# A recommender tower with picked and gathered embeddings: from looped to unrolled code, nine picked tables, another embedding layout

### What is the reference?

```python
e = stack([tbl_0[ids[:, 0]], ..., tbl_25[ids[:, 25]]], axis=1)          # (2048, 26, 128) float32
combined = concatenate([dense[:, None, :], e], axis=1)                  # (2048, 27, 128)
pairs = einsum('bfd,bgd->bfg', combined, combined)[:, IU0, IU1]         # (2048, 351)
h = concatenate([dense, pairs, dense], axis=1)                          # (2048, 607)
h = maximum(h @ W_top1 + b_top1, 0.0)                                   # 512 wide
h = maximum(h @ W_top2 + b_top2, 0.0)                                   # 256 wide
y = h @ W_top3                                                          # (2048, 1)
```

### Which lines change?

All loops are unrolled, so that every engine runs straight-line code. TensorE and ScalarE walk one common list of items (`schedule()`), in which the units of a tile are spread over its other items by matmul columns. Tables 1 and 6 go from the gathered to the picked ones: nine picked and 17 gathered, with 44 instead of 34 picks a chunk. The picked tables are padded to 128 partitions. The gathered rows go through a ring of five units in place of two whole tiles. `emb` keeps three tiles in place of four and is laid out group, feature, member instead of group, member, feature, so that ScalarE writes runs of four numbers (16 bytes). The indices come in two loads, the ScalarE queue starts only two loads at the beginning, and the results are stored by SyncE. The last two tiles use the same three-product fp32r path as the chunks, with 128 columns.

```diff
-TILE, CHUNK_TILES, LAP_TILES = P, 2, 4
+TILE, CHUNK_TILES = P, 2
-TURNS = [([8, 9], 8), ([10, 13], 8), ([19, 21], 8), ([0], 10)]
+TURNS = [([8, 9], 8), ([10, 13], 8), ([19, 21], 8), ([0, 1], 10), ([6], 10)]
-UNIT = 4
+UNIT_SIZES = [4, 4, 3, 3, 3]
+ROW_SLOTS = 5
+EMB_SLOTS = 3
+ODD_PICKS = 10
...
-def events(t, j, u):
-    cuts = (FIRST_CUTS if t == 0 else SECOND_CUTS if t == 1 else LAST_CUTS if t == TILES - 1
-            else LATER_CUTS[j])
...
+def filler(t):
+    gram = [("gram", t - 1, b) for b in range(GRAM_BATCHES)] if t else []
+    if t == 0:
+        return [("pick", 0, n) for n in range(PICKS)]
+    if t % 2:
+        c = (t + 1) // 2
+        first = ODD_PICKS if t > 1 else 2 * ODD_PICKS
+        picks = [("pick", c, n) for n in range(first)] if c < CHUNKS else []
+        mlp = [("mlp", (t - 3) // 2, m) for m in MLP_ITEMS] if t > 1 else []
+        if t == TILES - 1:
+            return gram + mlp + [("mlp", LAST_Q, m) for m in MLP_ITEMS]
+        return picks[:2] + gram + merge(mlp, picks[2:])
+    c = t // 2
+    first = ODD_PICKS if t > 2 else 2 * ODD_PICKS
+    picks = [("pick", c, n) for n in range(first, PICKS)]
+    return picks[:2] + gram + picks[2:]
...
+def schedule():
+    out = []
+    for t in range(TILES):
+        items = filler(t)
+        total = sum(columns(x) for x in items)
+        done, u = 0, 0
+        for x in items:
+            out.append(x)
+            done += columns(x)
+            while u < NU - 1 and done * UNIT_END[-1] >= total * UNIT_END[u]:
+                out.append(("unit", t, u))
+                u += 1
+        out += [("unit", t, v) for v in range(u, NU)]
...
-        rows = sb("rows", [P, 2, len(GATHERED), DIM])
-        emb = sb("emb", [P, LAP_TILES, GROUPS, MEMBERS, FEATURES])
+        rows = sb("rows", [P, ROW_SLOTS, 4, DIM])
+        emb = sb("emb", [P, EMB_SLOTS, GROUPS, FEATURES, MEMBERS])
...
-                    if not early(lap, j, 2):
-                        pool.wait_ge(unit_ready, NU * (number(lap, j) - 2) + u + 1)
+                    if n >= ROW_SLOTS:
+                        pool.wait_ge(unit_ready, n - ROW_SLOTS + 1)
...
-            with pe.Fori(1, LAPS) as lap:
-                steps(emit, lap - 1, [3])
-                steps(emit, lap, range(3))
+            for kind, *which in events:
...
-            with dve.Fori(2, CHUNKS) as c:
+            for c in range(2, CHUNKS):
+                split_pairs(c - 2)
                 build_one_hots(c)
-                split_pairs(c - 2)
```

More of the change, by code:

```diff
@@ L51 @@
 PART_KINDS = sorted(set(PARTS_OF.values()))
-RING = 3
 PART_AT = {f: sum(PARTS_OF[g] for g in PICKED[:n]) for n, f in enumerate(PICKED)}
 ALL_PARTS = sum(PARTS_OF[f] for f in PICKED)
+RING = 3
+UNIT_SIZES = [4, 4, 3, 3, 3]
+NU = len(UNIT_SIZES)
+UNIT_END = [sum(UNIT_SIZES[:u + 1]) for u in range(NU)]
+UNITS = [GATHERED[UNIT_END[u] - UNIT_SIZES[u]:UNIT_END[u]] for u in range(NU)]
+ROW_SLOTS = 5
+PLACE = {f: 1 + n for n, f in enumerate(GATHERED + PICKED)}
+EMB_SLOTS = 3
 SHIFTS = (FEATURES - 1) // 2
@@ L68 @@
 MLP_ITEMS = [(acc, k) for acc in range(ACCS) for k in range(LAST_K[acc] + 1)]
[L76 to L85, removed]
+SPANS = [(c * CHUNK, CHUNK) for c in range(CHUNKS - 1)] + [((TILES - 2 + j) * TILE, TILE) for j in range(2)]
+LAST_Q = len(SPANS) - 2
+SCRATCH_DMAS = 2 * MEMBERS
+ODD_PICKS = 10
 def merge(*lists):
@@ L113, in steps @@
[L113 to L135, removed]
@@ L138, in build, with columns @@
-def build(nc, ids, picked_ids, x_t, tables, w_pairs, w_dense_a, w_dense_b, b1, w2, b2, w3, eye, row_of, out):
-    ids_t = ids.rearrange("(t p) f -> t p f", p=P)
+def columns(event):
+    kind, which = event[0], event[1:]
+    if kind == "gram":
+        return 4 * BATCH_GROUPS * GROUP_COLS
+    if kind == "pick":
+        return 2 * len(TURNS[PICK_ITEMS[which[1]][0]][0]) * CHUNK
+    q, (acc, k) = which
+    return (3 if acc < H1_TILES and k > 0 else 4) * SPANS[q][1]
+def filler(t):
[14 more added lines that the diff above has]
+    return picks[:2] + gram + picks[2:]
@@ new lines, in schedule @@
+def schedule():
[11 more added lines that the diff above has]
+        out += [("unit", t, v) for v in range(u, NU)]
+    out += [("gram", TILES - 1, b) for b in range(GRAM_BATCHES)]
+    out += [("mlp", LAST_Q + 1, m) for m in MLP_ITEMS]
+    return out
@@ L207, in build @@
[L207 to L215, removed]
@@ L216, in build @@
-        last_y = [emb_2[0:1, CHUNK_TILES * hidden_at + j * TILE:CHUNK_TILES * hidden_at + (j + 1) * TILE]
-                  for j in range(CHUNK_TILES)]
+        y_row = h1[0:1, 0, :]
+        gram_flat = gram[:].rearrange("r s g q -> r (s g q)")
+        tile_cols = MEMBERS * FEATURES * GROUPS
+        last_gram = [gram_flat[:, j * tile_cols:(j + 1) * tile_cols].rearrange(
+            "r (s g q) -> r s g q", s=MEMBERS, g=FEATURES) for j in range(2)]
+        spare = emb[:, EMB_SLOTS - 1].rearrange("d q f s -> d (q f s)")
@@ new lines, in build @@
+        raw_tables, raw_at = [], {0: 0, 1: 0}
+        for f in PICKED:
+            home, n = (spare, 1) if f in TURNS[3][0] else (gram_flat, 0)
+            at = raw_at[n] if f not in TURNS[4][0] else 0
+            raw_tables.append(home[:, at:at + PARTS_OF[f] * DIM])
+            raw_at[n] = at + PARTS_OF[f] * DIM
+        wp_at = sum(PARTS_OF[f] for f in PICKED[:2]) * DIM
+        raw_wp = gram_flat[0:PAIR_ROWS, wp_at:wp_at + PAIR_TILES * HID1].rearrange("r (k n) -> r k n", k=PAIR_TILES)
+        wxb_at = sum(PARTS_OF[f] for f in PICKED[:6]) * DIM
@@ L222, in build @@
         turn_ps = [pb(f"turn_ps{i}") for i in range(2)]
[L224 to L227, removed]
+        index_in = [sem(f"index_in{i}") for i in range(2)]
+        ids_in = [sem(f"ids_in{k}") for k in range(NT)]
         table_in = [sem(f"table_in{n}") for n in range(len(PICKED))]
@@ L229, in build @@
         high_split, low_split = sem("high_split"), sem("low_split")
-        weights_in, row_in, eye_in = sem("weights_in"), sem("row_in"), sem("eye_in")
-        dense_summed = sem("dense_summed")
-        x_placed = sem("x_placed")
+        row_in, eye_in, wp_in, weights_in = sem("row_in"), sem("eye_in"), sem("wp_in"), sem("weights_in")
+        wp_high, wp_split, dense_summed = sem("wp_high"), sem("wp_split"), sem("dense_summed")
+        x_in, x_placed = [sem(f"x_in{i}") for i in range(2)], sem("x_placed")
@@ L239, in build @@
[L239 to L256, removed]
@@ L264, in table_half, with emb_place, turn_tables, landed @@
             return halves[:, half, at:at + PARTS_OF[PICKED[n]] * DIM]
-        def early(lap, j, tiles):
-            return isinstance(lap, int) and number(lap, j) < tiles
+        def emb_place(t, place, n):
+            return emb[:, t % EMB_SLOTS, :, place:place + n, :].rearrange("d q f s -> d f q s")
+        def turn_tables(turn):
+            n0 = PICKED.index(TURNS[turn][0][0])
+            return n0, n0 + len(TURNS[turn][0])
+        def landed(n):
+            return 16 * sum(UNIT_SIZES[m % NU] for m in range(n % ROW_SLOTS, n + 1, ROW_SLOTS))
         block = ctx.enter_context(nc.Block())
@@ new lines, in write_gram, with read_pairs @@
+            def write_gram(own, to):
+                for s in range(MEMBERS):
+                    sp.dma_start(to[0:FEATURES, :, s], own[s:GROUP_COLS:MEMBERS, s]).then_inc(scratch_out, 16)
+                    sp.dma_start(to[FEATURES:FEATURES + SHIFTS, WRAP_F:, s],
+                                 own[s:MEMBERS * SHIFTS:MEMBERS, s, WRAP_F:]).then_inc(scratch_out, 16)
+            def read_pairs(of, groups, col):
+                n = MEMBERS * groups
+                row = FEATURES * n
+                for k in range(PAIR_TILES):
+                    first = of[1 + PAIR_F * k, PAIR_F * k, 0, :]
+                    src = bass.AP(tensor=first.tensor, offset=first.offset,
+                                  ap=[[row, SHIFTS], [row + n, PAIR_F], [1, n]])
+                    sp.dma_start(raw_pairs[:, k, col:col + n], src
+                                 ).then_inc(pairs_in[k], 16)
@@ L360, in bounce_tile @@
                         sp.wait_ge(pairs_in[k], 16 * CHUNKS)
-                row = FEATURES * TILE
-                for k in range(PAIR_TILES):
-                    first = last_scratch[j, 1 + PAIR_F * k, PAIR_F * k, 0, :]
-                    src = bass.AP(tensor=first.tensor, offset=first.offset,
-                                  ap=[[row, SHIFTS], [row + TILE, PAIR_F], [1, TILE]])
-                    sp.dma_start(last_pairs[:, k, j * TILE:(j + 1) * TILE], src).then_inc(pairs_in[k], 16)
-            load_index(0, 0)
@@ L396, in _, with store @@
-            bounce(CHUNKS - 2, 0)
-            load_last()
-            for j in range(CHUNK_TILES):
-                bounce_tile(j)
+                read_pairs(last_scratch[j], GROUPS, j * TILE)
+            def store(q):
+                at, n = SPANS[q]
+                sp.wait_ge(mlp_taken, ACCS * (q + 1))
+                sp.dma_start(out[0:1, at:at + n], y_row[:, 0:n]).then_inc(y_out, 16)
```

(171 more changed lines are left out.)

457 lines of the change are left out of this document (131 added, 326 removed).

### What does the profiler show before the change?

One profiled execution on the slowest core, in us unless ns is written; L12 is line 12 of the kernel. 1 busy time (PEld: TensorE's weight loads), 2 busy tenths in 40 slices (PEclk: granted clock), 3 DMA queues, 4 the chain that ended last, 5 costly groups with the idle time before them and its releaser, 6 DMA issues.

```text
span 575.7 us, 8279 instructions
## 1 busy us (share of the span) xinstructions
PE 406.1 (71%) x2808; PEld 366.2 (64%) x2808; DVE 145.0 (25%) x324; ACT 207.6 (36%) x359; POOL 297.6 (52%) x308
## 2 busy tenths in 40 slices
PE   0031577875497759877679869876679769898797
PEld 0031477764397647776479757775579657797686
DVE  0011763510243005410244005410234005400100
ACT  0022252434034423443225423443225423476333
POOL 6775655656563665667355655667435665600000
PEclk9985787965787998998778888998769888999799
DMA  5544414142521415251421515251422415103520
GB/s 98 144 158 141 135 48 100 42 75 71 139 57 34 95 47 136 53 108 47 96 71 42 94 46 134 53 108 46 100 64 47 97 41 135 50 9 74 116 46 14
DMA packets 61692, 46.19 MB, mean 80 GB/s; under 512 B 41956, under 2 KB 55317, under 8 KB 61674
## 3 DMA queue, kind: packets, MB, share of 16 engines
q0 software_dynamic: 9728, 19.94, 16.8%
q1 hardware_dynamic: 50734, 24.21, 16.4%
q10 hardware_dynamic: 1212, 1.79, 1.1%
HBM read 38.55 MB, written 7.36 MB: 80 GB/s over the span
## 4 chain that ended last, share of the span: by engine, by line
PE 59%; issue 14%; another core or an unknown queue 13%; SPq 8%; DMA 2%; ACT 2%; DVE 2%; ACTq 0%
PE turn_ps L503 22%; PE gram_ps L483 16%; PE mlp_ps L537 13%; PE unit_ps L465 6%; SPq L372 4%; DVE one_hot L738 1%; DMA picked_ids_sb<-picked_ids 1%; PE turn_ps L567 1%; SPq L281 1%; PE gram_ps L567 1%; SPq L301 1%; SPq L313 1%; ACT gram L631 1%; DMA gram_scratch<-gram 1%
## 5 line engine op out<-in xcount | busy, mean ns | idle before, releaser
L414 POOL DMA_INDIRECT rows<-tbl,index x304 | 297.4, 978 | 206.9 <-issue 81.7
L503 PE MATMUL turn_ps<-one_hot,halves 125*128 125x256 f32 x928 | 172.5, 331 | 80.3 <-DVE one_hot L738 37.4
L738 DVE TENSOR_SCALAR one_hot<-picked_ids_sb,row_sb 125x512 fp32r<-125x512 int32 (+1 forms) x272 | 119.7, 467 | 342.8 <-PE turn_ps L503 162.7
L503 PEld LDWEIGHTS turn_ps<-one_hot,halves 125*128 125x128 f32 x928 | 143.2, 224 | 96.7 <-issue 56.9
L483 PE MATMUL gram_ps<-emb 128*108 128x108 f32 x1024 | 130.1, 275 | 19.1 <-issue 14.4
L483 PEld LDWEIGHTS gram_ps<-emb 128*108 128x108 f32 x1024 | 122.6, 190 | 23.8 <-issue 16.3
L620 ACT COPY emb<-unit_ps 128x512 f32<-128x512 f32 (+1 forms) x80 | 86.3, 1081 | 83.1 <-remote 48.3
L631 ACT COPY gram<-gram_ps 108x432 f32<-108x432 f32 x112 | 60.0, 538 | 143.5 <-remote 75.4
L465 PE MATMUL unit_ps<-eye_sb,rows 128*128 128x128 f32 x304 | 53.5, 301 | 25.1 <-DMA eye_sb<-eye 24.5
L537 PE MATMUL mlp_ps<-h,w_sb 128*128 128x256 f32 (+1 forms) x140 | 44.0, 434 | 33.6 <-ACT h L663 30.5
L465 PEld LDWEIGHTS unit_ps<-eye_sb,rows 128*128 128x128 f32 x304 | 41.2, 156 | 30.7 <-DMA eye_sb<-eye 24.5
(11 more groups left out here) (28 smaller groups left out, 69.2 us busy)
## 6 DMA issues: line engine op xcount, KB each, us to landing
picked_ids_sb<-picked_ids SPq DMA_DIRECT2D x24, 250.0 KB
gram_scratch<-gram SPq DMA_DIRECT2D x28, 182.2 KB
rows<-tbl,index POOLq DMA_INDIRECT x304
emb<-tbl SPq DMA_DIRECT2D x6, 500.0 KB
pairs<-gram_scratch SPq DMA_DIRECT2D x21, 117.0 KB
gram_scratch<-gram SPq DMA_DIRECT2D x28, 42.2 KB
x_tile<-x_t SPq DMA_DIRECT2D x16, 64.0 KB
picked_ids_sb<-picked_ids SPq DMA_DIRECT2D x8, 125.0 KB
```

Of the source, the lines that this page charges most:

```text
L414: nc.gpsimd.indirect_dma_start(out=rows[:, i, PLACE[f] - 1, :], out_offset=None, in_=tables[f], in_offset=bass.IndirectOffsetOnAxis(ap=ind ...
L503: last = nc.tensor.matmul(turn_ps[turn % 2][:, a * CHUNK:(a + 1) * CHUNK], halves[:, half, at:at + DIM], one_hot[:, n % RING, a * CHUNK:(a ...
L738: nc.vector.tensor_scalar(one_hot[:, n % RING, 0:(n1 - n0) * CHUNK], picked_ids_sb[:, n0:n1, :].rearrange("p a m -> p (a m)"), row_sb[:, k ...
```

### How long did it take before?

| what | before |
|---|---|
| time, median of 3 runs | 444.0 us (442.37 to 444.86) |
| span of the profiled execution | 575.7 us |
| instructions | 8279 |
| PE (TensorE matmul) busy | 406.1 us, 71%, 2808 instructions |
| ScalarE busy | 207.6 us, 36% |
| GpSimd busy | 297.6 us, 52% |
| VectorE busy | 145.0 us, 25% |
| mean granted TensorE clock | 0.855 of full speed |
| chain of work that ended last | PE 59%, issue 14%, another core or an unknown queue 13%, the SyncE queue 8% |

### What did the forecast say?

TensorE was taken as the bound: 90 us start plus 388 us for records, 478 us profiled, 369 us unprofiled if dense. Without density gained, 444 - 29 + 33 = 448 us; somewhat over half that distance gave 408 us, range 378 to 440.

### What happened to the run time?

New time over old: 1.146, so slower.

| kernel | time, median (range) | ratio to before, 95% interval |
|---|---|---|
| before | 444.4 us (442.4 to 445.1) | |
| after | 508.9 us (506.8 to 509.6) | 1.146 (1.142 to 1.150) |

The change makes the kernel 64.5 us slower. The profiled execution of the kernel after spans 506.9 us, as long as its timed runs; that of before spans 575.7 us against 444. The two spans can't be compared, and a profile of before that can be is among the experiments.

The account below looks back on a forecast made before the run.

Parts of the forecast that it names:

- The breaks of 7 to 8.5 us: One per chunk in the looped profile, no engine named; taken for loop back edges, about 38 us profiled, 29 us scaled.
- half of its gaps: TensorE's idle time: somewhat over half the distance from 448 us to the always-dense 369 us was expected to be gained.
- The rate of 7.6 matmul records per us: TensorE's dense rate, 304 records in 40 us at clock 1.00, against 628 in 120 us in the steady stretch.
- The sum: Whole kernel: 90 us start plus 388 us for some 2950 matmul records, 478 us profiled, 369 us unprofiled if always dense.
- Gathers, copies and ring: GpSimd loses 32 of 304 gathers, 31 us busy; ScalarE's 1081 ns copies shorten; the five-unit ring might couple GpSimd tighter.
- The added picks: Ten more picks a chunk on TensorE, 320 matmuls, 38 us; 32 dropped transposes give back some 5 us.
- The common order: One item order for TensorE and ScalarE, expected to act on TensorE's gaps; no size of its own given.
- The way to the other side: Strongest case for a slower kernel, about 460 us; slower by over 0.5% was given a chance of 0.13.
- code loading: In the slower case, the breaks come from loading instructions, which straight-line code has as well, so unrolling doesn't remove them.
- unpaid picks: In the slower case, the added TensorE picks, 38 us, stay without a gain from removed breaks to cover them.

### Why was the prediction wrong?

The time was forecast at 408 us, faster; it came to 508.9 us, 64.5 us slower than before. The main cause is the new item order: at the start of each of seven chunks it asks for picks whose ids are still being loaded, and TensorE stands still for 5.4 to 10 us, 45.8 us in all, and then runs at the lower clock for a while. With the Gram batches put ahead of those picks, and nothing else changed, the kernel takes 460.9 us: 48.0 of the 64.5 us.

- **The breaks of 7 to 8.5 us were taken for loop back edges that unrolling removes, worth 29 us. This is the first step that failed.** With its loops alone written out the old kernel takes 443.95 us against 443.3 for the looped one measured beside it, and the breaks are gone from its profile, which spans 442.0 us. They belonged to the profiled execution of the looped program, which was 1.3 times as long as the timed ones. What caused them stays open. The Trainium skill, "Runtime: NRT & Kernel Launch", section "Instruction fetch mechanics", says that a taken branch out of the loaded window stalls the fetch and that straight-line code is fetched ahead. The timed runs show no gain from taking the branches away; with the second half the profile of the unrolled kernel agrees: no piece of its chain without a named cause is longer than 1.13 us.
- **TensorE was taken for the bound of the old kernel, with half of its gaps to be won. This failed too.** In the profile of the old kernel with its loops written out, GpSimd gathers without a pause, one in 1.27 us, and TensorE is 91 to 97% busy in the steady part. The rate of 7.6 matmul records per us, read from a dense stretch of the looped profile and held up as the goal, is nearly what that steady part has already: 1809 records in 240 us, 7.5 per us.
- **The sum scaled TensorE's own work together with the profile's idle time, and this put it below 444 us.** It took 90 us for the start and 388 us for some 2950 records at 7.6 per us, and scaled both by 444.0 / 575.7 to 369 us. That leaves 299 us for the records, 9.9 per us; the densest 60 us of the old kernel's steady part have 497, 8.3 per us. But 28 picks in a row take 3.35 us in the long profiled execution and 3.36 us in the new kernel: its matmuls at full clock were not slower, so there was nothing to scale in them. With only the start scaled, the same terms give an estimate of 69 + 388 = 457 us, slower than before. That this lies near the 460.9 us measured without the stops is partly chance, since the start and the end are coarse in it.
- **Gathers, copies and ring were expected to release TensorE.** This came true in itself. The gathers of a chunk fall from 38 to 34, 48 to 43 us, ScalarE's copies of four tables from 1134 to 589 ns, and the 21.5 us that TensorE waited for gathered rows in the old kernel are gone. But the limit they lifted was replaced by TensorE itself: even without the stops a chunk takes it 49.3 us, where the old kernel's gathers took 48.
- **The added picks were priced at 38 us, 33 us net of the transposes.** The price per matmul, 0.12 us, holds: eight take 0.96 us in the new kernel. In the kernel's time they were worth less: with seven picked tables the new kernel is 22.3 us faster, though its stops grow by 20 us. With the stops gone as well, and the load of the ids moved, it is 449.0 against 460.9 us.
- **The common order was counted as a gain. This is the step that failed most.** It was the loss. Both halves of it stand in the code: one buffer of ids, loaded again only when the last one-hot of a chunk is built, as in the old kernel, and, new, `picks[:2]` first in the next tile. The old order left every other tile free of picks, and the load of the ids, up to 9 us of VectorE's waiting, fell into it unseen.
- **The way to the other side was named as code loading with unpaid picks, about 460 us.** The code loading is ruled out by the old kernel with its loops written out, 443.95 us. The ring of five units isn't the cost either: with it, seven tables and the Gram batches first, GpSimd waits 5.5 us in all for TensorE. The unpaid picks may be a part of what is left: with seven tables 51.4 us follow the last gather, with nine 60.8. That 460 us is also the time without the stops is chance.

What is left of the 64.5 us when the stops are gone is 16.5 us. The traces put it at the end of the kernel. The last gather ends at 402.6 us there and at 401.0 us in the old kernel with its loops written out, but 61 us follow it instead of 41. While the last Gram products go through the scratch, the old order has TensorE busy for 11.09 of 11.89 us with layers held back; the new one has none left, idles for over 11 us and ends at a mean clock near 0.57. This part was read, not tried.

### What carries over to other kernels?

When the profiled span and the timed runs disagree by a third, as 575.7 and 444 us here, no stall in that profile should be priced, and no busy time scaled, before a profile of the right length confirms it. Here writing the loops out gave one, and it showed another engine as the limiter. In a static order, look for each buffer that is refilled only after its last reader, and put other work between that reader and the first user of the refill, at least as long as the load (here a stop of 6 us, hidden by 6.6 us of Gram batches). At the end of a kernel, look for work to hold back for the last trip through memory (read from the traces here, not tried). Moving work from the limiting engine to one that is 91 to 97% busy paid nothing here: it moved the limit.

### What did the runs show of the hardware?

- Hardware loops on all engines cost nothing measurable in timed runs here (443.95 us unrolled against 443.3 looped), yet under the profiler the looped program took 575.7 us and the unrolled one 442.0 us. Five breaks of 7.0 to 8.5 us that the chain put down to no engine make up 38 of these 134 us. In one of them, 7.38 us long, TensorE, ScalarE and VectorE did nothing and GpSimd gathered for 3.97 us; in the five together TensorE was busy for 12.2 us and GpSimd for 21.0. Their cause is open.
- Behind an idle time of 5.72 us TensorE's clock was at its lower level, 1.2 GHz: eight picks took 2.04 us at a granted clock of 0.50, and 0.96 us elsewhere. At the end of the kernel, behind 11.6 us of idle time, the mean clock stayed at 0.57 for 16.9 us, with short dependent matmuls, TensorE busy for 14.03 us of them. The Trainium skill, "TensorE: Matmul & The Clock Gate", Part 1, says that the gate passes either half or all pulses, depending on recent activity; the two levels in these rows agree.
- An indirect gather of 128 rows of 512 bytes occupied GpSimd for about 1.0 us and came every 1.27 us, with 0.30 us between two even when nothing had to be waited for.
- A copy by ScalarE of 128x512 float32 numbers from PSUM took 1134 ns when it wrote single numbers 108 bytes apart, and 589 ns when it wrote runs of four numbers (16 bytes).
